# A two-layer recurrent block: tiles 0 and 1 in sequence, with norms eight slots apart

## What was changed

Units run tile by tile, so each unit of tile 0 takes a weight block of its own. Only x of tile 0 comes in f32; it is cast block by block, and unit 0 runs over the input blocks outermost. Weight block 0 goes through the software queue like the others, and x of tile 1 is queued there at slot 2, between the loads of weight blocks 5 and 6 (x of tile 2 at slot 6, of tile 3 at slot 9). z has two buffers, used in turn. Every tile's norm stands at slot 8t + 11. Residual blocks are loaded from unit 8 on instead of unit 16, x is packed in two slabs a tile instead of four, and the first loads of layer 1's weights no longer wait for a z buffer.

```diff
@@ -20,15 +20,14 @@
...
-UNITS = [(t, k) for k in range(NB) for t in (0, 1)] + [(t, k) for t in range(2, T) for k in range(NB)]
+UNITS = [(t, k) for t in range(T) for k in range(NB)]
...
-STAT_AT = {0: 19, 1: 25, 2: 31, 3: 37, 4: 43}
-STAT_AT.update({t: 8 * t + 11 for t in range(5, T)})
+STAT_AT = {t: 8 * t + 11 for t in range(T)}
...
-    squares = (4, 8, 15, 16) if t == 0 else (at - 5, at - 5, at - 4, at - 3) if t < 5 else (at - 8, at - 6, at - 3, at - 3)
+    squares = (at - 8, at - 6, at - 3, at - 3)
...
-    ADD1_AT[at - 4 if t < 5 else at - 3] = t
+    ADD1_AT[at - 3] = t
...
-ZUSE = {0: (0, 1), 1: (1, 1), 2: (2, 1), 3: (3, 1), 4: (1, 2), 5: (0, 2), 6: (1, 3), 7: (0, 3)}
+ZUSE = {t: (t % 2, t // 2 + 1) for t in range(T)}
...
-        y1buf = [y1a, z1]
+        xf = y1a[:, 0:NB * N]
+        y1buf = [y1a, z0]
...
-            if ZUSE[q][0] == 2:
-                return zx[:, lo * N:hi * N]
-            if ZUSE[q][0] == 3:
-                return y1a[:, lo * N:hi * N]
...
-            def load_first(t):
-                for k in range(NB):
-                    sp.dma_start(out=xf[t][:, k * N:(k + 1) * N],
-                                 in_=xt[t, k // 2][:, (k % 2) * N:(k % 2 + 1) * N]).then_inc(s_xf[t][k], 16)
-
-            load_first(0)
-            for gi, w in enumerate((wg_d, wv_d, wd_d)):
-                sp.dma_start(out=wf[:, gi * 1024:(gi + 1) * 1024], in_=w[0]).then_inc(s_wf[gi], 16)
+            for k in range(NB):
+                sp.dma_start(out=blk(xf, k), in_=xt[0, k // 4][:, (k % 4) * N:(k % 4 + 1) * N]).then_inc(s_xf[k], 16)
             sp.dma_start(out=bpk[:, :], in_=bpk_d).then_inc(s_bpk, 16)
-            load_first(1)
...
             def load_res(u):
                 t, k = UNITS[u]
-                sp.wait_ge(s_z, u - 3 if u >= 20 else u - 11)
-                sp.dma_start(out=ring(xres, u, 4), in_=xt[t, k // 2][:, (k % 2) * N:(k % 2 + 1) * N]).then_inc(s_xres[u % 4], 16)
+                sp.wait_ge(s_z, u - 3 if u >= 12 else u - 7)
+                sp.dma_start(out=ring(xres, u, 4), in_=xt[t, k // 4][:, (k % 4) * N:(k % 4 + 1) * N]).then_inc(s_xres[u % 4], 16)
...
-                    sp.wait_ge(s_st[1][0], 16 * ZUSE[6][1])
-                    sp.wait_ge(s_st[1][1], 16 * ZUSE[6][1])
+                    sp.wait_ge(s_st[0][0], 16 * ZUSE[6][1])
+                    sp.wait_ge(s_st[0][1], 16 * ZUSE[6][1])
...
-                if 16 <= s + 3 < NU:
+                if 8 <= s + 3 < NU:
...
-                if s == 46:
+                if s == 44:
                     for k in range(NB):
...
-                for c in (2 * h, 2 * h + 1):
-                    g.dma_start(out=xin[t % 3][:, 2 * c * N:(2 * c + 2) * N],
-                                in_=xt[t, c]).then_inc(s_xbf[t % 3], 16)
+                g.dma_start(out=xin[t % 3][:, 4 * h * N:(4 * h + 4) * N], in_=xt[t, h]).then_inc(s_xbf[t % 3], 16)
...
-            g.wait_ge(s_xf[1][3], 16)
+            load_wa(0)
+            g.wait_ge(s_xf[4], 16)
             for k in range(1, 4):
                 load_wa(k)
...
-                if t < 2:
-                    residual = blk(xf[t], k)
-                else:
-                    g.wait_ge(s_xres[u % 4], 16 * (u // 4 - 3))
+                if t == 0:
+                    residual = blk(xf, k)
+                else:
+                    g.wait_ge(s_xres[u % 4], 16 * (u // 4 - 1))
...
-                if s < 4:
-                    load_wa(4 + s)
-                if s == 4:
-                    load_x(2, 0)
-                    load_x(2, 1)
-                if s in (16, 17, 25, 33, 41):
-                    t = {16: 3, 17: 4, 25: 5, 33: 6, 41: 7}[s]
+                if s in (0, 1, 3, 4):
+                    load_wa({0: 4, 1: 5, 3: 6, 4: 7}[s])
+                if s in (2, 6, 9, 17, 25, 33, 41):
+                    t = {2: 1, 6: 2, 9: 3, 17: 4, 25: 5, 33: 6, 41: 7}[s]
...
-                if s == 45:
-                    g.wait_ge(s_st[3][0], 16)
-                    g.wait_ge(s_st[3][1], 16)
+                if s == 12:
+                    g.wait_ge(s_z, 8)
                     g.memset(bass.AP(y1a, 0, [[NB * (N + 1), 128], [N + 1, NB]]), 0.0).then_inc(s_zero, 1)
...
-                        if c == 0:
-                            g.wait_ge(s_z, 16)
...
-                        if c == 0:
-                            g.wait_ge(s_st[2][0], 16)
-                            g.wait_ge(s_st[2][1], 16)
...
-                v.wait_ge(s_xf[0][k], 16)
-                v.tensor_copy(out=blk(xbf[0], k), in_=blk(xf[0], k)).then_inc(s_xc[0], 1)
-            for gi, w in enumerate((wgb, wvb, wdb)):
-                v.wait_ge(s_wf[gi], 16)
-                v.tensor_copy(out=w[:, 0:1024], in_=wf[:, gi * 1024:(gi + 1) * 1024]).then_inc(s_wc, 1)
+                v.wait_ge(s_xf[k], 16)
+                v.tensor_copy(out=blk(xbf[0], k), in_=blk(xf, k)).then_inc(s_xc, 1)
...
-
-            for k in range(NB):
-                v.wait_ge(s_xf[1][k], 16)
-                v.tensor_copy(out=blk(xbf[1], k), in_=blk(xf[1], k)).then_inc(s_xc[1], 1)
...
-                if t == 0:
-                    p.wait_ge(s_xc[0], NB)
-                elif t >= 2:
-                    p.wait_ge(s_xbf[t % 3], 64 * (t // 3 + (t % 3 == 2)))
-                elif k == 0:
+                if u == 0:
                     for kc in range(NB):
-                        p.wait_ge(s_xc[1], kc + 1)
+                        p.wait_ge(s_xc, kc + 1)
                         for gi, w in enumerate((wgb, wvb, wdb)):
-                            mm = p.matmul(out=bank[b + gi][:, :], lhsT=wt(w, 0, kc), rhs=blk(xin[1], kc),
+                            if kc == 0:
+                                p.wait_ge(s_wa[0][gi], 16)
+                            mm = p.matmul(out=bank[gi][:, :], lhsT=wt(w, 0, kc), rhs=blk(xin[0], kc),
                                           start=(kc == 0), stop=(kc == NB - 1))
                             if kc == NB - 1:
                                 mm.then_inc(s_trio, 1)
                     return
+                if t >= 1 and k == 0:
+                    p.wait_ge(s_xbf[t % 3], 32 * (t // 3 + (t % 3 != 0)))
                 for gi, (w, freed) in enumerate(((wgb, s_sg), (wvb, s_xs), (wdb, s_sd))):
-                    if k == 0 and t == 0:
-                        p.wait_ge(s_wc, gi + 1)
-                    elif t < 2:
+                    if t == 0:
                         p.wait_ge(s_wa[k][gi], 16)
                     if u >= 2:
                         p.wait_ge(freed, u - 1)
```

More of the change, by code:

```diff
@@ L73 @@
 W_AT = {20 + 3 * i: (i // 4, i % 4) for i in range(12)}
-ZUSE = {0: (0, 1), 1: (1, 1), 2: (2, 1), 3: (3, 1), 4: (1, 2), 5: (0, 2), 6: (1, 3), 7: (0, 3)}
+ZUSE = {t: (t % 2, t // 2 + 1) for t in range(T)}
 def build_nc():
     nc = bass.Bass("TRN2", target_bir_lowering=False)
-    xt = nc.dram_tensor("xt", [T, 4, 128, 2 * N], F32, kind="ExternalInput").ap()
+    xt = nc.dram_tensor("xt", [T, 2, 128, 4 * N], F32, kind="ExternalInput").ap()
     wg_d = nc.dram_tensor("wg", [NB, 128, 1024], F32, kind="ExternalInput").ap()
@@ L140, in build_nc @@
         s_wa = [[sem(f"w{g}{k}_in") for g in "gvd"] for k in range(NB)]
-        s_xf = [[sem(f"xf{t}_{k}_in") for k in range(NB)] for t in range(2)]
-        s_wf = [sem(f"wf_{g}_in") for g in "gvd"]
-        s_xc, s_wc = [sem("x0_cast"), sem("x1_cast")], sem("w_cast")
+        s_xf = [sem(f"xf{k}_in") for k in range(NB)]
+        s_xc = sem("x0_cast")
         s_wr, s_wk, s_wo = sem("wr_in"), sem("wk_in"), sem("wo_in")
@@ L146, in build_nc @@
         s_xres = [sem(f"xres{i}_in") for i in range(4)]
-        s_st = [[sem(f"z{i}_out{h}") for h in range(2)] for i in range(4)]
+        s_st = [[sem(f"z{i}_out{h}") for h in range(2)] for i in range(2)]
         s_y1 = [sem(f"y1_{k}_in") for k in range(NB)]
@@ L164, in build_nc @@
         block = es.enter_context(nc.Block())
-        zx = wkb[:, :].bitcast(F32)
         zqb = zq[:, :].bitcast(BF16)
-        xf = [y1a[:, 0:NB * N], wrb[:, :].bitcast(F32)]
-        wf = wob[:, :].bitcast(F32)
-        y1buf = [y1a, z1]
+        xf = y1a[:, 0:NB * N]
+        y1buf = [y1a, z0]
         xk = [xra, xbf[1]]
@@ L909 @@
         m["xt"] = np.ascontiguousarray(
-            x[b].reshape(T, N, 4, 2, 128).transpose(0, 2, 4, 3, 1)).reshape(T, 4, 128, 2 * N)
+            x[b].reshape(T, N, 2, 4, 128).transpose(0, 2, 4, 3, 1)).reshape(T, 2, 128, 4 * N)
         in_maps.append(m)
```

## What the kernel has to compute

```python
def layer0(x, Wg, bg, Wv, bv, Wd, bd):
    g, v, d = x @ Wg + bg, x @ Wv + bv, x @ Wd + bd
    x_scan = sigmoid(g) * tanh(v)
    a = 0.001 + 0.998 * sigmoid(d)
    return linear_scan(x_scan, a)          # h[s] = a[s] * h[s-1] + x_scan[s]

def layer1(x, W_r, W_k, W_v, mu_r, mu_k):
    x_prev = shift by one position, zero first
    xr = mu_r * x + (1 - mu_r) * x_prev
    xk = mu_k * x + (1 - mu_k) * x_prev
    return sigmoid(xr @ W_r.T) * (square(relu(xk @ W_k.T)) @ W_v.T)

x = layernorm(x + layer0(x, ...))          # over the 1024 features
x = layernorm(x + layer1(x, ...))
```

## The kernel as it stood

| what | before |
|---|---|
| time, median of 3 (lowest to highest) | 720.21 us (719.99 to 721.27) |
| profiled execution: its time, span of its slowest core | 720.96 us, 719.3 us |
| busy: PE, DVE, ACT, POOL | 96%, 70%, 61%, 52% of the span |
| chain that ended last: PE at layer 0 (L787), at layer 1 (L811) | 34%, 43% |
| TensorE's recorded waits up to 340 us: for zqs of VectorE | 3.6 us in 3, the longest 1.3 |
| the same: for the first wg block by the software queue | 2.2 us in 1 |
| share of the DMA engines, 40 to 50 and 50 to 60 us | 1.09, 1.06 |
| DMA rate, 10 to 15 and 40 to 50 us | 307, 162 GB/s |

### Profiler output for the unedited kernel

How to read it: one execution, slowest core, us unless ns; L and a number is a source line. 1 busy time by engine, 2 the same in 40 slices (tenths; PEclk the granted TensorE clock), 3 DMA queues, 4 the chain that set the end, 5 groups by cost and what they waited for, 6 DMA issues and landing times.

```text
span 719.3 us, 11820 instructions; the slowest of 8 cores (715.6 to 719.3 us)
## 1 busy us (share of the span) xinstructions
PE 693.6 (96%) x3209; PEld 320.1 (45%) x3271; DVE 506.7 (70%) x504; ACT 439.8 (61%) x664; POOL 372.9 (52%) x387
## 2 busy tenths in 40 slices
PE   7899999999999999999999999999999999999993
PEld 3344444444443444444444444444444444444472
DVE  3544566596968778788977768486775848778467
ACT  0344344837374664675859595794949669495753
POOL 0684768759495888768570613416061241605232
PEclk9999999999999999999999999999999999999997
DMA  8899007477749388934133340605124060421123
GB/s 242 163 165 174 5 1 108 90 213 131 205 64 261 106 174 225 248 78 167 45 127 109 115 121 15 220 1 182 53 95 142 1 234 1 153 82 59 60 118 117
DMA packets 41391, 87.58 MB, mean 122 GB/s; under 512 B 3696, under 2 KB 5744, under 8 KB 39536
## 3 DMA queue, kind: packets, MB, share of 16 engines
q1 hardware_dynamic: 31584, 68.74, 29.4%
q0 software_dynamic: 9744, 18.09, 16.4%
HBM read 71.35 MB, written 33.55 MB: 146 GB/s over the span
## 4 chain that ended last, share of the span: by engine, by line
PE 81%; DVE 5%; issue 5%; POOL 4%; DMA 2%; SPq 1%; ACT 1%; DVEq 0%; POOLq 0%; ACTq 0%
PE b L811 43%; PE b L787 34%; POOL zs L344 2%; DMA wrb<-xt 2%; PE b L845 1%; PE psm L820 1%; DVE z L605 1%; DMA wgb<-wg 1%; SPq L230 1%; DVE zq L614 1%; DVE acc L619 1%; POOL aa L321 1%; DVE wkb L605 1%; PE psq L822 1%; DVE zqs L623 1%
## 5 line engine op out<-in xcount | busy, mean ns | idle before, releaser
L589 DVE TENSOR_TENSOR_SCAN z<-aa,carry,sg 128x512 f32<-128x512 f32 x48 | 73.4, 1529 | 53.9 <-POOL carry L328 35.8
L811 PE MATMUL b<-kab,wob 128*128 128x512 bf16 x439 | 97.4, 379 | 0.5
L350 POOL TENSOR_TENSOR r<-r,y1a 128x512 f32<-128x512 f32 x32 | 37.1, 1183 | 110.9 <-DVE r L654 110.9
L787 PE MATMUL b<-xbf,wgb 128*128 128x512 bf16 x370 | 89.4, 383 | 4.2 <-DMA wgb<-wg 2.2
L787 PE MATMUL b<-xbf,wvb 128*128 128x512 bf16 x364 | 88.0, 381 | 0.9 <-DVE sg L577 0.3
L787 PE MATMUL b<-xbf,wdb 128*128 128x512 bf16 x370 | 88.2, 379 | 0.4
L460 ACT ACTIVATE rl<-b 128x512 f32<-128x512 f32 x64 | 37.9, 594 | 74.4 <-PE b L811 62.6
L321 POOL TENSOR_SCALAR aa<-aa 128x512 f32<-128x512 f32 x64 | 44.6, 696 | 61.4 <-ACT aa L427 58.6
L421 ACT ACTIVATE sg<-b,bpk_s 128x512 f32<-128x512 f32 x64 | 44.0, 687 | 47.2 <-PE b L787 24.9
L427 ACT ACTIVATE aa<-b,bpk_s 128x512 f32<-128x512 f32 x64 | 44.1, 689 | 46.1 <-PE b L787 45.0
L350 POOL TENSOR_TENSOR r<-r,z 128x512 f32<-128x512 f32 x24 | 27.8, 1181 | 83.5 <-DVE r L654 83.5
(11 more groups left out here) (124 smaller groups left out, 1236.5 us busy)
## 6 DMA issues: line engine op xcount, KB each, us to landing
yt<-r SPq DMA_DIRECT2D x14, 1024.0 KB, 5.1
xres<-xt SPq DMA_DIRECT2D x48, 256.0 KB, 4.4
y1d<-z SPq DMA_DIRECT2D x12, 1024.0 KB, 5.5
z<-y1d SPq DMA_DIRECT2D x32, 256.5 KB, 6.4
y1a<-y1d SPq DMA_DIRECT2D x24, 256.5 KB, 6.3
xbf<-xt POOLq DMA_DIRECT2D x16, 256.0 KB, 8.2
y1a<-xt SPq DMA_DIRECT2D x8, 256.0 KB, 6.5
wrb<-xt SPq DMA_DIRECT2D x8, 256.0 KB, 12.2
```

The source lines that it names most:

```text
L350: g.tensor_tensor(out=zb, in0=zb, in1=y1now(t, k), op=ALU.add).then_inc(s_res, 1)
L589: v.tensor_tensor_scan(out=zcols(t, k, k + 1), data0=ring(aa, u, 2), data1=ring(sg, u, 2), initial=carry[:, k:k + 1], op0=ALU.mult, op1=AL ...
L787: mm = p.matmul(out=bank[b + gi][:, :], lhsT=wt(w, k, kc), rhs=blk(xin[t % 3], kc), start=(kc == 0), stop=(kc == NB - 1))
L811: mm = p.matmul(out=bank[gidx % 6][:, :], lhsT=wt(w, k, kc), rhs=blk(rhs, kc), start=(kc == 0), stop=(kc == NB - 1))
```

## A guess before measuring

TensorE was taken to set the end, hardly ever idle from about 28 us, so only its waits count. 720.2 - 4.2 (norms) + 5.5 (start) = 721.5 us, range 717 to 726.

## Timing with the edit

New time over old: 1.015, so slower.

The changed kernel takes 731.40 us (median of 4 runs, 729.89 to 731.94); its time is 1.015 of that of the kernel before, with a 95% interval of 1.013 to 1.017. The forecast was 721.5 us. The profiled execution's slowest core has a span of 729.3 us, against 719.3 before.

A forecast was written before the change was run, and what follows sets the result against it.

The forecast's parts named there:

- the change counts only at the start and at the norms: Whole kernel: TensorE is hardly ever idle from about 28 us, so only its waits at start, for weights and at three norms matter.
- The norms: Three norms, set eight slots apart: TensorE's waits there, for zqs, the folded squares, were expected to vanish, -4.2 us.
- The three old stalls: Windows 150 to 165, 185 to 200 and 222 to 245 us: each loses about 1.4 us of TensorE time, 4.2 together.
- the start: Tile 0's units, each needing its own weight block: unit 8 starts near 64 us against 60, plus 1.5 for the clock; +5.5 us.
- the landing of the last weight block: Start of the kernel: the eighth weight block was to land near 60 us, as the two queues overlap a little.
- the engines' time for the bytes: Until the eighth weight block is in: 7.3 MB by software takes 50.4 us, 3.1 MB by hardware 10.5 us.
- The start of the old unit 8: Kernel before: unit 8 put at 60 us, as unit 19, twelve units later in the forecast's count, ends at 123.
- the last block set unit 8: End of the start: the eighth weight block lands near 60 us and unit 8 starts near 64.
- The charge of 1.5 us for the clock: At the start: a wait also lowers TensorE's clock (0.57 in 28 to 31 us, 1.3 us of work); 1.5 us charged.
- The way to the other side: Transfers keep pace, waits are short, clock holds: start costs only 1.5 us, total 717.5 us; chance of over 0.2% faster 0.34.

## Looking back

### Why the prediction was wrong

The main cause of the slowdown: taken tile by tile, the first eight units (tile 0) need all eight weight blocks of layer 0, and unit 8, the first of tile 1, needs x of tile 1 as well. All of it came through the software queue, 7.3 MB written, at 152 GB/s of the time that the transfer engines gave it. The data came later than TensorE could have used them. On the slowest core TensorE waited 15.8 us for weights, and unit 8 began at 75.36 us instead of 60.71, 14.65 us late. From there to layer 1 the changed kernel gained 5.2 us (297.8 us instead of 303.0), so layer 1 began 9.4 us late. The profiled span rose by 10.0 us, and the median time by 11.3, from 720.1 to 731.4.

That it is the transfers was shown by leaving some out. Without the loads of weight blocks 4 to 7 unit 8 began at 57.81 us and the kernel took 718.7 us. Without the load of x of tile 1 it began at 66.82 and the kernel took 723.8 us. The old kernel with only its units put in sequence took 727.5 us, with unit 8 at 66.97. So about 6.3 of the 14.65 us come with the sequence alone, and the 8.4 us that remain agree with the 8.5 us that came back when x of tile 1 was not loaded. Worked back from the first norm's matmuls, the median of the eight cores gives much the same: 11.8 us late in all, 5.9 with the sequence alone, 6.3 back without x of tile 1. Those were measured in different kernels, and that they add up so well is no proof that they are independent: the old kernel in sequence reads the same x and weights and brings them sooner, part of them by the other queue, with x in four slabs a tile and without the four residual blocks that the changed kernel loads before unit 8, and how much of the 8.4 us belongs to each of these is open.

Point by point:

- The prediction held that the change counts only at the start and at the norms, that the start loses and the norms gain, and that the first is larger. That was right: layer 1 itself changed by 0.6 us.
- The norms were put at -4.2 us. They gave -5.2 us. The stretches 150 to 165, 185 to 200 and 222 to 245 us are filled with matmuls now, without a wait for the folded squares. The three old stalls had cost 1.56, 1.57 and 2.10 us; the prediction had 1.4 for each, from the busy time in its windows, and 0.3 us of the third lay ahead of its window.
- The term that was mis-sized is the start: +5.5 us forecast, 14.65 measured. The step that failed is the landing of the last weight block, put near 60 us; its three parts landed at 66.7 to 69.2. (The start of the old unit 8, put at 60, was 60.71.) The prediction added up the engines' time for the bytes, 50.4 us by software and 10.5 by hardware, as if the engines were full from the start. The bytes were right (7.3 MB by software, 3.1 by hardware) and the software rate nearly so (146 GB/s forecast, 152 measured). The hardware queue took 15.3 us for its 3.17 MB instead of 10.5, 207 GB/s and not 299. Even so the sum up to 67 us was 63.2 us, only 2.3 more than forecast. The larger part is a term that was put at nothing: time in which the engines were not full. Their share was 0.32 in the first 5 us and 0.63 from 15 to 20 us, which is about 5 us of engine time, and the last packets came thinly, 0.32 from 65 to 70 us.
- Why the hardware queue was slower is not shown. Working beside the software queue is not enough to explain it: in the first 5 us, with no packet of the software queue moved, it had 101 GB/s (237 in the first 5 us of the kernel before); residual blocks beside a busy software queue (28 to 67 us) came at 164 GB/s in the changed kernel and at 290 in the kernel before. The change also packs x in two slabs a tile instead of four, so these blocks lie otherwise in HBM; no run put that back. Nor is it shown that closing the gaps would have helped: with weight blocks 1 to 3 issued at once the gap from 15 to 20 us was filled, the hardware queue fell to 181 GB/s, and unit 8 began at 75.49 us.
- The prediction also let the last block set unit 8, four microseconds behind its landing. In fact block 6, queued behind x of tile 1, landed at 62.98 and held unit 6 until 63.22 us; block 7 had landed by 69.2, before unit 7 began at 70.18. Two whole units were left to run, and they began at a granted clock of 0.50: 12.1 us (63.22 to 75.36) for what takes 10.36 at full clock. The charge of 1.5 us for the clock was near the 1.8 lost there.
- My own first account of the miss, that the place of x of tile 1 in the queue was most of it, fell as well. Put behind the last weight block, it let unit 6 start at 53.74 us, but then unit 8 waited for it until 70.36, and the kernel took 728.4 us: only 3 to 4 us came back. Nor was it the late issue of blocks 1 to 3; issued at once, they left unit 6 waiting 10.07 us, and the time was 730.5 us. The order in the queue mostly shares the wait out among the units, since the same data has to come before unit 8.
- The way to the other side named in the prediction, transfers that keep pace, did not come about. Of the kernels run here only the one without four of the weight blocks was faster than the kernel before.

The Trainium skill, page "DMA: Bandwidth & Descriptors", section "Queues, rings and completion order", says that each transfer engine takes turns between the queues that have work for it. The trace fits this without proving it: the blocks of tile 0's x landed a median 10.8 us after issue with weight block 0 in the other queue, and 6.5 us after it in the old kernel, but the hardware queue was slower already in the first 5 us (101 GB/s), when the other queue had moved nothing.

### What to carry to other kernels

When work is reordered at a kernel's start, write for each unit what has to have landed by then, add up the bytes of each queue in issue order, and leave room for time in which the transfer engines are not full. Take a queue's rate as a range: the hardware queue's was 290 GB/s in one kernel and 164 in the other, both for residual blocks beside a busy software queue. Ask for the first unit that waits and not only for the last transfer, since all units behind it have still to run, at first at the lower clock. Letting each resident block serve two tiles while blocks are arriving halves the weight bytes needed per unit; here giving that up cost more (6.3 us at unit 8 with the order alone) than the relaxed norms gave back (5.2 us).

### What the runs showed of the hardware

- The software queue, casting f32 to bf16, wrote 152 GB/s of the engines' time in the first 67 us of the changed kernel, which is 304 GB/s read; the hardware queue alone, without a cast, moved 294 GB/s of its own time in the first 20 us of the old kernel (4.98 MB in 84.8%). A cast on the way thus brought no more f32 through than a plain load does, though half as many bytes were written.
- The cores drifted apart more where transfers bound them. The first norm's matmuls began between 88.2 and 96.1 us on the eight cores of the changed kernel; at the first norm of the old kernel, which came later, the spread was 119.0 to 122.9 us. The slowest core sets the time, so this start cost more (14.65 us at unit 8) than the median core shows (11.8). Why some cores get their data later was not tried.
- A store of 1 MB, a median 5.8 us to its landing in the changed kernel, took 17.1 us on one core of the run without blocks 4 to 7, with six loads of z for layer 1, four residual blocks and a weight load issued in the same 30 us.
